# A pooled scan with experts: set-up and scan in one block, and six rows of z on TensorE instead of four

## The diff under test

The two blocks become one. The code of the set-up stands ahead of that of the scan on each engine, with no meeting of all engines in between. The last chunk of the set-up (turn 0 now takes chunk 15, turn i chunk i - 1) is routed after the scan's first score sum, the first six left sides are loaded once 14 of the 16 chunks are stored, and buffers are placed so that the two parts do not overlap where both are in use. In the scan TensorE now sums rows 0 to 5 of the 16 rows (tile and lane) of z: the whole of tile 0, whose lane 0 comes from `first_lane`, and two rows of tile 1, whose lane 0 VectorE has added in. VectorE's additions of pairs and lanes take the other ten rows. The products for the scores lie behind the six rows, in a tile that is larger by six rows' worth. Lane 0 of tile 0's values is no longer formed in `values`.

```diff
-            iteration(CHUNKS - 1, None, False)
...
+        Z_PE = LANES + 2
+        prod = nb("prod", [P, (Z_PE + (G - ACT_TILES) * LANES) * MD, HD])
+        prod_dve = prod[:, Z_PE * MD:, :]
+        mixed = prod[:, 0:GL * MD, :].rearrange("p (t l m) d -> p t l (m d)", t=G, l=LANES)
+        mixed_rows = prod[:, 0:GL * MD, :].rearrange("p (j m) d -> p j m d", m=MD)
+        z_pe = ps[Z_BANK][:, 0:Z_PE * HD].rearrange("p (l d) -> p l d", l=Z_PE)
...
 sync, between the two parts
+                sp.wait_ge(q_stored, 16 * BATCH * (CHUNKS - 2))
+                sp.wait_ge(pad_stored, 16 * CHUNKS)
+                for u in range(LEFTS):
+                    load_left(0, u)
+                store_q(CHUNKS - 2, q_late)
+                store_q(CHUNKS - 1, q_late)
+                sp.wait_ge(xnt_stored, 16 * (CHUNKS + 1))
+                sp.wait_ge(gate_stored, 16 * (CHUNKS + 1))
+                sp.wait_ge(q_late, 2 * 16 * BATCH)
...
 first_lane (TensorE)
-                        pe.matmul(z_pe, both_t[u % 3][:, k, PE_TILE * P:(PE_TILE + 1) * P],
-                                  w_scan[:, k, 0:HD].unsqueeze(1).broadcast_to([P, LANES, HD]), start=(k == 0), stop=False)
+                        pe.matmul(z_pe[:, 0:LANES, :], both_t[u % 3][:, k, 0:P],
+                                  w_scan[:, k, 0:HD].unsqueeze(1).broadcast_to([P, LANES, HD]), start=(k == 0), stop=False,
+                                  skip_group_check=True)
 other_lanes (TensorE)
-                    for m in range(MD):
-                        mm = pe.matmul(z_pe, ident[:, :], mixed[:, PE_TILE, :, m * HD:(m + 1) * HD],
-                                       start=False, stop=(m == MD - 1))
+                    for m in (1, 2, 0):
+                        if m == 0:
+                            pe.wait_ge(v_free, UNROLL * i + u + 1)
+                        mm = pe.matmul(z_pe, ident[:, :], mixed_rows[:, 0:Z_PE, m, :],
+                                       start=False, stop=(m == 0), skip_group_check=True)
 values (TensorE)
+                        skip = HD if t == 0 else 0
                         for k in range(KC):
-                            mm = pe.matmul(ps[V_BANKS[t // 2]][:, (t % 2) * C:(t % 2 + 1) * C],
-                                           both_t[u % 3][:, k, t * P:(t + 1) * P], w_scan[:, k, :],
+                            mm = pe.matmul(ps[V_BANKS[t // 2]][:, (t % 2) * C + skip:(t % 2 + 1) * C],
+                                           both_t[u % 3][:, k, t * P:(t + 1) * P], w_scan[:, k, skip:C],
                                            start=(k == 0), stop=(k == KC - 1))
 square (ScalarE)
-                    nc.scalar.copy(z[u % 2][:, Z_DVE:GL, 0:HD], z_pe).then_inc(z_pe_copied, 1)
+                    nc.scalar.copy(z[u % 2][:, 0:Z_PE, 0:HD], z_pe).then_inc(z_pe_copied, 1)
                     act.wait_ge(z_ready, n + 1)
-                    for j in range(GL):
-                        if j == Z_DVE:
+                    for j in (*range(Z_PE, GL), *range(Z_PE)):
+                        if j == 0:
                             act.wait_ge(z_pe_copied, n + 1)
 VectorE
-                    products(prod, 0, G - ACT_TILES, u).then_inc(prod_ready, 1)
+                    products(prod_dve, 0, G - ACT_TILES, u).then_inc(prod_ready, 1)
...
-                    o = mixed[:, 0:PE_TILE, :, 0:HD]
-                    nc.vector.tensor_tensor(o, v_lanes[:, 0:PE_TILE, 0:1, :].broadcast_to([P, PE_TILE, LANES, HD]), o,
+                    o = mixed[:, 1:G, :, 0:HD]
+                    nc.vector.tensor_tensor(o, v_lanes[:, 1:G, 0:1, :].broadcast_to([P, G - 1, LANES, HD]), o,
                                             ALU.add).then_inc(v_free, 1)
-                terms = mixed[:, 0:PE_TILE, :, :].rearrange("p t l (m d) -> p (t l) m d", m=MD)
+                terms = mixed_rows[:, Z_PE:GL, :, :]
...
-                    nc.vector.tensor_tensor(z[u % 2][:, 0:Z_DVE, 0:HD], terms[:, :, 0, :], terms[:, :, 1, :], ALU.add).then_inc(z_ready, 1)
+                    nc.vector.tensor_tensor(z[u % 2][:, Z_PE:GL, 0:HD], terms[:, :, 0, :], terms[:, :, 1, :], ALU.add).then_inc(z_ready, 1)
...
                 for u in range(LANES):
                     products_for_act(0, u)
                     products_for_dve(0, u, True)
                     sum_scores(0, u)
+                    if u == 0:
+                        route(CHUNKS - 1)
```

More of the change, by code:

```diff
@@ L91, in build @@
         X = sb("X", [P, SLOTS, C])
[L93 removed]
+        tokens = ExitStack()
         def tb(name, shape):
@@ L165, in build, with cb @@
             "gate_ready", "gate_turned", "gate_copied", "gate_stored"))
-        weights = ctx.enter_context(ExitStack())
+        tokens.close()
+        def cb(name, shape):
+            return ctx.enter_context(nc.sbuf_tensor(name, shape, F32))
+        exp_xt = cb("exp_xt", [P, KC, TOK])
+        exp_x = cb("exp_x", [P, G, C])
+        hidden = [cb(f"hidden{j}", [P, 2, TOK]) for j in range(2)]
+        gates = cb("gates", [P, GATES, TOK])
+        weights = ExitStack()
         def wb(name, shape):
             return weights.enter_context(nc.sbuf_tensor(name, shape, F32))
+        ident_rows = wb("ident_rows", [P, G * C])
+        ones = wb("ones", [P, P])
         sq = wb("sq", [P, KC * C])
@@ L543, in build, with chunk_of_turn @@
+        def chunk_of_turn(i):
+            return CHUNKS - 1 if isinstance(i, int) and i == 0 else i - 1
         weights.close()
-        tokens.close()
-        def cb(name, shape):
-            return ctx.enter_context(nc.sbuf_tensor(name, shape, F32))
-        both_t = [cb(f"both_t{j}", [P, KC, TOK]) for j in range(3)]
         scan = ctx.enter_context(ExitStack())
@@ L683, in build, with copy_turns @@
         with nc.Block() as block:
+            def copy_turns(eng, copy, which):
+                for n, (dest, _) in enumerate(turns):
+                    if n % 2 == which:
+                        eng.wait_ge(turned, n + 1)
+                        copy(dest, ps[Q[n % len(Q)]][:, :]).then_inc(turn_copied[which], 1)
             @block.sync
@@ new lines, in store_q @@
+                def store_q(i, stored=q_stored):
+                    for h in range(2):
+                        sp.wait_ge(q_copied[h], i + 1)
+                    at = chunk_of_turn(i) * G
+                    for b in range(BATCH):
+                        sp.dma_start(state_rows(0, b, at + PAD),
+                                     X[b * HALF:(b + 1) * HALF, bass.ds(at, G), :].rearrange("p s c -> p (s c)")
+                                     ).then_inc(stored, 16)
+                assert 2 * BATCH * pads == CHUNKS
@@ new lines, in _ @@
+                for g in range(G):
+                    sp.dma_start(ident_rows[:, g * C:(g + 1) * C],
+                                 identity.rearrange("(a c) -> a c", a=1).broadcast_to([P, C])).then_inc(idr_loaded, 16)
+                store_q(0)
+                sp.wait_ge(idr_loaded, 16 * G)
+                for i in range(3):
+                    pad(i)
+                load_next(2)
+                store_q(1)
+                pad(3)
+                with sp.Fori(3, CHUNKS - 1) as i:
+                    load_next(i)
+                    store_q(i - 1)
+                    pad(i + 1)
@@ L701, in load_part, with load_left @@
                     sp.dma_start(part_in[u][:, :, :], part_dram[:, bass.ds(i * (OUT_UNROLL * G) + u * G, G), :]).then_inc(part_loaded[u], 16)
+                def load_left(i, u):
+                    n = UNROLL * i + u
+                    k = sp.snap(step_of(n))
+                    row = sp.snap(place_of(n) * G + PAD - (1 << k))
+                    sp.wait_ge(left_free, n + 1)
+                    back = u - STORED_BACK
+                    if n - STORED_BACK < FINAL if isinstance(n, int) else True:
+                        sp.wait_ge(x_stored[back % UNROLL], 16 * BATCH * (i + back // UNROLL + 3))
+                    stand(sp, "sp")
+                    for b in range(BATCH):
+                        sp.dma_start(left[u % LEFTS][b * HALF:(b + 1) * HALF, :, :].rearrange("p s c -> p (s c)"),
+                                     state_rows(k & 1, b, row)).then_inc(left_loaded[u % LEFTS], 16)
                 def body(i, first, last=False):
@@ L705, in body @@
                         n = UNROLL * i + u
-                        k = sp.snap(step_of(n))
-                        row = sp.snap(place_of(n) * G + PAD - (1 << k))
-                        sp.wait_ge(left_free, n + 1)
-                        back = u - STORED_BACK
-                        if not last or n - STORED_BACK < FINAL:
-                            sp.wait_ge(x_stored[back % UNROLL], 16 * BATCH * (i + back // UNROLL + 3))
-                        stand(sp, "sp")
-                        for b in range(BATCH):
-                            sp.dma_start(left[u % LEFTS][b * HALF:(b + 1) * HALF, :, :].rearrange("p s c -> p (s c)"),
```

(148 more changed lines are left out.)

474 lines of the change are left out of this document (155 added, 319 removed).

## The computation

```python
def _combine(left, right, W):                      # LANES = 4, hd = 64
    q = left.reshape(B, T, LANES, hd)
    k = right.reshape(B, T, LANES, hd)
    v = ((left + right) @ W).reshape(B, T, LANES, hd)
    scores = jnp.einsum('btld,btmd->btlm', q, k) * hd ** (-0.5)
    att = jax.nn.softmax(scores, axis=-1)
    z = jnp.einsum('btlm,btmd->btld', att, v)
    z = _rms_norm(z) / (1.0 + jnp.arange(LANES))[None, None, :, None]
    return left + z.reshape(B, T, C)

def _pscan2(x, W, identity):
    d = 1
    while d < T:
        ident = jnp.broadcast_to(identity, (B, d, C))
        x = _combine(jnp.concatenate([ident, x[:, :-d]], axis=1), x, W)
        d *= 2
    return x

U, _, Vt = svd(W_scan_raw); W = U @ Vt             # polar factor
xn = _layernorm(x)
q = _pscan2(xn @ W_up.T, W, identity)
out = x + (q * (xn @ W_v.T)) @ W_proj.T + experts(xn)   # gelu, top-4 gates
```

## The kernel as it stood

| what | value |
|---|---|
| median of three runs | 2982.33 us |
| the profiled execution | 2983.96 us, span 2982.1 us |
| VectorE busy | 2780.8 us (93%) |
| TensorE matmul busy | 2683.6 us (90%) |
| ScalarE busy | 2656.6 us (89%) |
| GpSimd busy | 1924.9 us (65%) |
| chain that ended last | DVE 52%, issue 20%, PE 17%, ACT 2% |

### One profiled run, no edit

One profiled execution on the slowest core, in us unless ns is written; L12 is line 12 of the kernel. 1 busy time (PEld: TensorE's weight loads), 2 busy tenths in 40 slices (PEclk: granted clock), 3 DMA queues, 4 the chain that ended last, 5 costly groups with the idle time before them and its releaser, 6 DMA issues.

```text
span 2982.1 us, 55920 instructions
## 1 busy us (share of the span) xinstructions
PE 2683.6 (90%) x11580; PEld 2048.3 (69%) x11580; DVE 2780.8 (93%) x2564; ACT 2656.6 (89%) x14922; POOL 1924.9 (65%) x813
## 2 busy tenths in 40 slices
PE   8976889989999899889899899889898998999988
PEld 7854666766767676666677667667677676766667
DVE  6769999999999999999999999999999999999962
ACT  3326999999999999999999999999999999999972
POOL 1015777676676767676676766767776677676754
PEclk9987999999999999999999999999999999999999
DMA  7661344343434334343334343434434343442227
GB/s 224 199 179 50 107 115 126 105 121 95 139 92 129 111 106 134 92 135 106 116 107 131 106 120 111 116 120 106 120 103 130 92 140 101 113 128 76 87 94 263
DMA packets 127744, 361.47 MB, mean 121 GB/s; under 512 B 19440, under 2 KB 23808, under 8 KB 127488
## 3 DMA queue, kind: packets, MB, share of 16 engines
q1 hardware_dynamic: 122368, 341.93, 39.9%
q10 hardware_dynamic: 5120, 17.30, 1.5%
HBM read 216.02 MB, written 143.13 MB: 120 GB/s over the span
## 4 chain that ended last, share of the span: by engine, by line
DVE 52%; issue 20%; PE 17%; ACT 2%; POOL 1%; DVEq 1%; DMA 1%; SPq 0%; POOLq 0%; ACTq 0%
DVE prod L1218 14%; DVE prod L1154 13%; DVE score L1176 5%; DVE prod_act L1154 5%; DVE prod L1228 5%; PE ps L932 4%; PE ps L945 4%; PE ps L910 4%; DVE hidden L1251 3%; DVE prod L1236 3%; PE ps L899 1%; PE ps L1017 1%; DVE s_exp L1203 1%; PE ps L892 1%; DVE s_sum L1194 1%
## 5 line engine op out<-in xcount | busy, mean ns | idle before, releaser
L797 POOL TENSOR_TENSOR r_rms<-ms,neg_half 128x16 f32<-128x16 f32 x192 | 656.0, 3417 | 425.4 <-ACT z_sq L1062 425.4
L1069 ACT ACTIVATE z<-z,r_rms 128x64 f32<-128x64 f32 x3072 | 755.1, 345 | 5.6 <-POOL r_rms L797 5.5
L1062 ACT ACTIVATE z_sq<-z 128x65 bf16<-128x65 f32 x3072 | 743.5, 265 | 0.0
L910 PE MATMUL ps<-w_scan,both_t 128*128 128x256 f32 x3072 | 697.9, 380 | 0.7 <-ACT both_t L1034 0.7
L1218 DVE TENSOR_TENSOR prod<-ps,s_exp 128x3072 f32<-128x3072 f32 x192 | 644.1, 3355 | 21.5 <-DVE score L1176 6.7
L910 PEld LDWEIGHTS ps<-w_scan,both_t 128*128 128x128 f32 x3072 | 586.3, 191 | 81.7 <-ACT both_t L1034 1.1
L932 PE MATMUL ps<-exp_xt,up_t 128*128 128x512 f32 x1152 | 587.2, 657 | 57.1 <-DVE hidden L1251 29.3
L1062 ACT ACTIVATION_READ_ACCUMULATOR z_sq<-z 128x1 f32 x3072 | 638.3, 208 | 0.0
L823 POOL TENSOR_TENSOR X<-left,z 128x1024 f32 (+1 forms) x192 | 418.7, 2181 | 305.8 <-ACT z L1069 299.0
L1042 ACT ACTIVATE prod_act<-prod_act 128x64 f32<-128x64 f32 x2304 | 554.9, 250 | 27.1 <-DVE prod_act L1154 27.1
L945 PE MATMUL ps<-down_t,hidden 128*128 128x256 f32 x2304 | 527.3, 382 | 3.8 <-DVE hidden L1251 3.7
(11 more groups left out here) (121 smaller groups left out, 2960.5 us busy)
## 6 DMA issues: line engine op xcount, KB each, us to landing
state<-X SPq DMA_DIRECT2D x384, 256.0 KB, 3.3
left<-state SPq DMA_DIRECT2D x384, 256.0 KB, 3.8
gates<-gate_dram SPq DMA_DIRECT2D x256, 256.0 KB, 4.4
xnt_dram<-xn_t ACTq DMA_DIRECT2D x16, 512.0 KB, 4.4
state<-ident_rows SPq DMA_DIRECT2D x16, 512.0 KB, 4.7
exp_xt<-xnt_dram SPq DMA_DIRECT2D x16, 512.0 KB, 4.6
v_dram<-hidden SPq DMA_DIRECT2D x16, 512.0 KB, 4.4
exp_x<-in_L_attn_x_dram SPq DMA_DIRECT2D x16, 512.0 KB, 5.2
```

Of the source, the lines that this page charges most:

```text
L797: pool.tensor_tensor(r_rms[u % 2][:, :], ms[u % 2][:, :], neg_half[:, :], ALU.pow).then_inc(rms_ready, 1)
L910: mm = pe.matmul(ps[V_BANKS[t // 2]][:, (t % 2) * C:(t % 2 + 1) * C], both_t[u % 3][:, k, t * P:(t + 1) * P], w_scan[:, k, :], start=(k == ...
L1062: ins = nc.scalar.activation(z_sq[:, j, :], z[u % 2][:, j, :], ACT.Square, scale=(1 + j % LANES) * HD ** -0.5, accum_out=ms[u % 2][:, j:j ...
L1069: ins = nc.scalar.activation(z[u % 2][:, j, 0:HD], z[u % 2][:, j, 0:HD], ACT.Copy, scale=r_rms[u % 2][:, j:j + 1])
```

## Measured

New time over old: 1.0112, so slower.

The kernel after takes 3019.86 us, the median of four runs (3010.96 to 3022.64), against 2982.45 us before (four runs; the 2982.33 us of the table above is the median of the first three): a ratio of 1.0112, 95% interval 1.0091 to 1.0133. The profiled execution took 3010.96 us, its span is 3009.1 us. It is the fastest of the four, so what follows splits 27 of the 37 us between the medians.

A forecast was written before the change was run, and what follows sets the result against it. The prediction took VectorE as the first limit, with ScalarE setting the new floor after the change. From 2982 us it took 36 us for 192 shorter rounds and 12 us at the joint: 2934 us, range 2902 to 2966.

The forecast's parts named there:

- VectorE is the first limit, two additions a sixth shorter save 0.33 us a round: In the scan, VectorE's two additions on rows of z go from 12 rows to 10, saving about 0.33 us a round.
- ScalarE's copy 0.10 us longer: In each scan round, ScalarE's copy of z grows from 256 to 384 elements, costing 0.10 us more.
- TensorE 0.45 us more: In each scan round, summing z costs TensorE 0.68 us more, the first tile's values 0.23 less: 0.45 us net.
- Demands of 13.23 us for VectorE, 13.47 for ScalarE and 13.05 for TensorE, hence a round of 13.60: Per scan round, ScalarE sets the floor; with its present idle the round takes 13.60 us, 0.19 us less.
- The joint gives 12 us: Between set-up and scan, 7 us of VectorE idle and some 5 us of last-turn waits go, about 12 us together.
- The other side: TensorE paces three rounds of four, 3035 us: In 144 rounds with experts, TensorE's 0.45 us more costs 65 us; less the joint's 12, 3035 us; chance of slower 0.06.

## Review

### Why the prediction was wrong: fixed durations in a loop that hangs on phase

The forecast was 2934 us (2902 to 2966), faster with a chance of 0.9; measured were 3019.86 us against 2982.45, a ratio of 1.0112.

The main cause is a shift of phase between VectorE and GpSimd. The change takes some 0.27 us of additions out of a VectorE round and puts 0.10 us into ScalarE's copy of z. Both bring closer together the start of VectorE's large score products (2.55 us, two inputs in SBUF) and the start of GpSimd's inverse root (2.90 us alone), which ScalarE's squares release. Before, the root mostly started 0.3 to 1.1 us ahead of the products, 0.84 us in the median; after, 0.07 us. A root that takes over 4.2 us is called held. Held were 2 roots of 174 before and 56 of 172 after: the 17 that started behind the products (4.4 to 5.2 us), 37 of the 38 that started with them or up to 0.02 us ahead (5.3 us), two of the four at 0.03 us, and none of the 113 with more lead. GpSimd's later instructions then come late and meet VectorE's. The sum of sides stretches the shares (softmax weights times the inverse sum): all 34 shares behind a held root took 1.0 or 2.0 us, the other 52 took 0.3. The new state stretches the pair addition (0.81 us alone): 1.57 us in the mean behind a held root, 1.02 behind the others.

The number that shows it: with one wait more on VectorE, so that the root always starts ahead of the large products, and no work changed, no root was held and the kernel took 1.0017 of before instead of 1.0112. With ScalarE's copy alone put back to four rows (two rows of z then hold ones), 14 roots of 176 were held and it took 0.9896.

What the held roots cost is seen on VectorE, the fullest engine. Means in ns and waits in us, between 400 and 2800 us of the profiled executions:

| kernel | roots held | pair addition | shares (once in two rounds) | VectorE's wait for TensorE's values | ratio to before |
|---|---|---|---|---|---|
| before | 2 of 174 | 1052 (0.95 us alone) | 509 | 2.7 us | 1 |
| after | 56 of 172 | 1192 (0.81 us alone) | 761 | 12.9 us | 1.0112 |
| after, ScalarE copies four rows | 14 of 176 | 1002 | 597 | 5.4 us | 0.9896 |
| after, with the added wait | 0 of 173 | 886 | 494 | none listed | 1.0017 |

From before to after the pair addition costs 0.14 us a round more, the shares 0.13, the wait for TensorE 0.06, and the last addition 0.13 less: 0.19 us a round more, against 0.21 measured. The saving was real and was more than eaten up by stalls on the same engine.

The Trainium skill, page "SBUF — State Buffer", section "Who interferes with whom", states that a VectorE instruction with two SBUF inputs contends with a GpSimd instruction that reads SBUF, that the loser fully blocks, and that the issue order decides who loses. For the pair addition the traces agree: VectorE's pair addition, with two SBUF inputs, was stretched to as much as 2.66 us under the new state, while the addition whose one input lies in PSUM stayed at 0.94 to 0.96 us under the same instruction.

Point by point:

- *VectorE is the first limit, two additions a sixth shorter save 0.33 us a round.* Right in kind, a little too large: alone the additions went from 0.95 to 0.81 us and from 0.96 to 0.83. The 1052 ns that the forecast took for the first was a mean with stalls in it (0.95 alone), and that was the hint that was passed over: a mean above the value of its sister of the same shape meant that something else was already in its way.
- *ScalarE's copy 0.10 us longer.* Right: 379 to 476 ns. Its weight was missed. Taking that 0.10 us back alone brought the ratio from 1.0112 to 0.9896, 65 us, of which the copies' own time is 20.
- *TensorE 0.45 us more.* Right as a load: the six sums with the unit matrix stretch over 2.10 us instead of 1.46, and the values over 3.40 instead of 3.62, 0.42 us in all.
- *Demands of 13.23 us for VectorE, 13.47 for ScalarE and 13.05 for TensorE, hence a round of 13.60.* This is the step that failed, and in it VectorE's term. VectorE was busy for 13.70 us of a round (2350.48 us in 171.5 rounds), ScalarE for 13.46 and TensorE for 12.84. The round went from 2480.2 / 180 = 13.78 us to 2519.0 / 180 = 13.99. The sum held every duration fixed and put GpSimd at nothing without a reason. What counted was when GpSimd's instructions started.
- *The joint gives 12 us.* Right in kind, somewhat small: the joined block alone, with z summed as before, gave 0.9943 of 2992.43, 17 us, and VectorE's first scan products start at 194.34 us instead of 209.12.
- *The other side: TensorE paces three rounds of four, 3035 us.* The time was near, but VectorE's wait for TensorE's values grew by 10 us only, of the 38.8 us that 15 bodies of the scan lost. With VectorE adding twelve rows again and TensorE's load untouched the kernel took 1.0016 of before. With TensorE's load put back instead (two rows of z left out) two executions took 2990.41 and 2995.93 us and two 3067.12 and 3073.36, and none the 2935 us that this reason asks for.

What stays open: without any held root the six rows still stand at 1.0017 against 0.9943 for the joined block alone, 22 us. VectorE's added wait of 63.9 us is 0.37 us a round, 0.10 more than the 0.27 that its additions save, or some 20 us over 192 rounds; so the wait itself may be nearly all of it, an estimate that no run tests. TensorE's longer sum of z (1.46 to 2.10 us) stands ahead of ScalarE's copy and so may move the root in the same way as the copy does; with TensorE's load put back the lower two executions were at 1.0002, and what share it has no run separates. With half of the new state left out the kernel took 1.0184 of before: the pair addition fell to 1025 ns, but 116 of 169 roots were held and VectorE waited 73.6 us for TensorE's values. Why these came so late is not shown.

### What to carry to other kernels

Where VectorE and GpSimd both read SBUF in a tight loop, write down the start of each GpSimd instruction against VectorE's two-input instructions, not only busy shares; a saving of 0.1 to 0.3 us on one engine can cost more than it saves: here about 2.4 us on the root in a third of the rounds. If a small GpSimd instruction lies on a chain, letting VectorE's long products wait for what releases it is worth a trial: here it brought 1.0112 to 1.0017, no better than the kernel before, while 0.10 us less on the engine that releases the root brought 0.9896, with two rows of z left out. A mean that is above that of an instruction of the same shape is the sign to look at the distribution.

### What the runs showed of the hardware

- The edge between a held root (over 4.2 us) and a free one is sharp. In the kernel after, no root with a lead of 0.04 us or more on the large products was held (those at 0.05 to 0.08 us took 2.91 or 2.92 us); of those with 0.02 us or less all but one were (5.32 to 5.34 us where they led by 0.01 or 0.02).
- A held root takes the rest of VectorE's products and then 2.76 us of its own; alone it takes 2.90 us for 16 elements in each partition. The small products (128x768, 0.96 us), which run just ahead of the large ones, hold it too: before, a root that started at 1518.00 us, 0.09 us into them, took 3.63 us. So most roots before were held a little (3401 ns mean) and slipped in between the two products. Two did not: they led the large products by 0.45 and 0.83 us and still took 5.77 and 6.14. The products and the root at 1518 us, in the kernel before:

```profile
1517.91 0.95 DVE L1154 TENSOR_TENSOR prod_act<-left,rel 128x768 f32<-128x768 f32 x1
1518.78 2.57 DVE L1154 TENSOR_TENSOR prod<-left,rel 128x2304 f32<-128x2304 f32 x1
```

```profile
1518.00 3.63 POOL L797 TENSOR_TENSOR r_rms<-ms,neg_half 128x16 f32<-128x16 f32 x1 [2.30 <-ACT z_sq L1062]
```

- VectorE's score sum, a reduction with one SBUF input, neither holds it nor is stretched (2553 ns before and after).
- Once started, the root did not hold the products: they took 2.57 us under it. The new state, over 1024 elements, did hold the pair addition, and the sum of sides the shares. The Trainium skill, page "SBUF — State Buffer", section "Terms", says that the shared ports are held for the full instruction; for the state the stretched pair additions agree, for the root the 2.57 us do not, and the measurement decides.
- Less work made this loop slower, and more work or waiting made it faster: against the 1.0112 of the kernel after, half of the new state left out gave 1.0184, twelve rows on VectorE again 1.0016, the added wait 1.0017.
